# Softplus summed on TensorE, GpSimd's products and LayerNorm scalings at other places, weights quantised in two parts

## The diff under test

- The state (1, 1) leaves AHEAD_STATES: its dA goes through the PSUM banks.
- sp_lost leaves VectorE. 1 + e is written to SBUF (sp_one), and TensorE adds -(1 + e), 1, e, ln(1 + e) and relu(v) in five matmuls, at an earlier place.
- GpSimd does the h_quant product ahead of the hC of the chunk before, and the LayerNorm scaling of p behind hC of chunk 6. VectorE does f_res behind the scan of (6, 1), and the statistics of f ahead of the scan of (7, 0).
- Gate and up weights are quantised first, between the steps of the first two tiles of x; down weights and the tap weights come behind, and are turned in the third iteration. The loads of gate and up weights are four in place of six.

```diff
-    AHEAD_STATES = [(1, 1), (2, 0), (2, 1), (3, 0), (4, 0)]
+    AHEAD_STATES = [(2, 0), (2, 1), (3, 0), (4, 0)]
...
+                self.fresh = self.head if i != FIRST + 1 else None
...
 GpSimd, iteration
-                    if c == 7 and k.norm:
-                        layer_norm(p_mv, p_rstd, p_shift, 0, TS, "p", norms(i))
+                    if c == 0 and k.end:
+                        a, b = k.end
+                        by_block(h_xn[:, a:b], h_q[:, a:b], h_sc[:, a:b], (b - a) * HB, "h_round", feeds(i - 3), "h_quant")
...
                     if k.has_chunk(c - 1):
                         hC_chunk(k, c - 1)
-                    if c == 0 and k.end:
-                        a, b = k.end
-                        by_block(h_xn[:, a:b], h_q[:, a:b], h_sc[:, a:b], (b - a) * HB, "h_round", feeds(i - 3), "h_quant")
...
+                    if c == 7 and k.norm:
+                        layer_norm(p_mv, p_rstd, p_shift, 0, TS, "p", norms(i))
                     if c == 7 and k.start:
                         layer_norm(f_mv, f_rstd, f_shift, *k.start, "f", feeds(i))
...
 GpSimd, quantize
+                a, b = tiles(FIRST)
                 pool.wait_ge(S["wq_inv"], 1)
+                weight_blocks(w_inv, 0).then_inc(S["wq_norm"], 1)
+                by_block(x_xn[:, a:b], f_n[:, a:b], x_inv[:, a:b], (b - a) * XB, "x_inv", 1, "x_norm")
+                pool.wait_ge(S["wq_inv"], 2)
+                weight_blocks(w_inv, 1).then_inc(S["wq_norm"], 1)
                 pool.wait_ge(S["wq_round"], 1)
+                weight_blocks(w_sc, 0).then_inc(S["wq_ok"], 1)
+                by_block(x_xn[:, a:b], x_q[:, a:b], x_sc[:, a:b], (b - a) * XB, "x_round", 1, "x_quant")
+                pool.wait_ge(S["wq_round"], 2)
+                weight_blocks(w_sc, 1).then_inc(S["wq_ok"], 1)
...
 ScalarE, iteration
                 dA_ahead(k, 4, 0)
+                dA(k, 1, 1)
                 dA(k, 3, 1)
...
-                dA(k, 5, 1)
                 if k.prep:
-
                     act.wait_ge(S["sp_exp"], pr)
                     act.wait_ge(S["sp_relu"], pr)
-                    nc.scalar.activation(a_ps[:], sp_exp[:], ACT.Identity, bias=1.0).then_inc(S["sp_one"], 1)
+                    nc.scalar.activation(sp_one[:], sp_exp[:], ACT.Identity, bias=1.0).then_inc(S["sp_one"], 1)
                     nc.scalar.activation(sp_ln[:], sp_exp[:], ACT.Ln, bias=1.0).then_inc(S["sp_ln"], 1)
+                dA(k, 5, 1)
                 if k.end:
-                    for q in range(NF):
-                        hidden_piece(k, q)
-
-
+                    hidden_piece(k, 0)
+                    hidden_piece(k, 1)
                 dA(k, 6, 0)
-                dA(k, 6, 1)
                 if k.prep:
                     act.wait_ge(S["dt_sum"], pr)
                     nc.scalar.copy(dt[1 - par][:], a_ps[:]).then_inc(S["dt_ok"], 1)
+                if k.end:
+                    hidden_piece(k, 2)
+                dA(k, 6, 1)
...
                 dA(k, NC, 0)
-                dA_ahead(k, NC + 1, 1)
                 dA_ahead(k, NC + 2, 0)
...
 VectorE, iteration
-                if k.prep:
-
-                    dve.wait_ge(S["sp_one"], pr)
-                    nc.vector.scalar_tensor_tensor(sp_lost[:], a_ps[:], -1.0, sp_exp[:], ALU.add, ALU.subtract
-                                                   ).then_inc(S["sp_lost"], 1)
...
+                scan_state(k, 6, 1)
                 if k.end:
 
                     ea, eb = k.end
...
                     last.then_inc(S["f_res"], 1)
-                scan_state(k, 6, 1)
...
-                scan_state(k, 7, 0)
-                dBx_chunk(k, 8)
-                if k.body:
-                    add_big(h_xn[:, ba:bb], h_m[:, ba:bb], h_q[:, ba:bb], "h", BF)
                 if k.start:
...
                     stats(fx[n], f_bn, f_mv, sa, sb, "f", feeds(i))
+                scan_state(k, 7, 0)
+                dBx_chunk(k, 8)
                 if k.body:
+                    add_big(h_xn[:, ba:bb], h_m[:, ba:bb], h_q[:, ba:bb], "h", BF)
                     take_big(h_m[:, ba:bb], h_q[:, ba:bb], "h", BF)
...
 TensorE, iteration
+                if k.prep:
+
+                    pe.wait_ge(S["sp_one"], pr)
+                    pe.wait_ge(S["sp_ln"], pr)
+                    nc.tensor.matmul(a_ps[:].rearrange(flat), minus_ident[:], sp_one[:].rearrange(flat), start=True, stop=False)
+                    nc.tensor.matmul(a_ps[:].rearrange(flat), ones[:, 0:P], ones[:], start=False, stop=False)
+                    for term in (sp_exp, sp_ln, sp_relu):
+                        last = nc.tensor.matmul(a_ps[:].rearrange(flat), ident[:], term[:].rearrange(flat),
+                                                start=False, stop=term is sp_relu)
+                    last.then_inc(S["dt_sum"], 1)
                 if k.end:
                     pe.wait_ge(S["h_evac"], (feeds(i - 3) - 1) * NF + 1)
                     hidden_piece(k, 2)
```

More of the change, by code:

```diff
@@ L55, in macaron_mamba_kernel @@
     CHUNKS = NSEQ * NC
-    ZEROS = 1 + CN + len(AHEAD_STATES)
+    ZEROS = 2 + CN + len(AHEAD_STATES)
     LN_EXP = "natural_log_exp_and_others"
@@ L119, in macaron_mamba_kernel @@
         w_m = h_m[:].rearrange(tokens)[:, 0:WCOLS]
-        in_tap = up[:].rearrange(tokens)[:, 0:NH * TAPS * DM].rearrange("p (k d) -> p k d", d=DM)
+        WPARTS = ((slice(0, 2 * NF * DM), slice(0, 2 * NF * DM // QB)), (slice(2 * NF * DM, WCOLS), slice(2 * NF * DM // QB, WCOLS // QB)))
         hqT = sb("hqT", [P, NF, NT * P])
@@ L131, in macaron_mamba_kernel @@
         nT = sb("nT", [P, TAPS - 1 + L])
-        sp_abs, sp_exp, sp_ln, sp_relu, sp_lost = (sb(f"sp_{n}", [P, NH, L]) for n in ("abs", "exp", "ln", "relu", "lost"))
+        sp_abs, sp_exp, sp_ln, sp_relu, sp_one = (sb(f"sp_{n}", [P, NH, L]) for n in ("abs", "exp", "ln", "relu", "one"))
+        ones = sb("ones", [1, HL])
         xc = [sb(f"xc{k}", [P, NH, L]) for k in range(2)]
@@ L143, in macaron_mamba_kernel @@
         hC = [sb(f"hC{k}", [P, CN, NH, L]) for k in range(RING)]
+        in_tap = hC[0][:].rearrange("p c a b -> p (c a b)")[:, 0:NH * TAPS * DM].rearrange("p (k d) -> p k d", d=DM)
         y3 = sb("y3", [P, TS, DI])
@@ L157, in macaron_mamba_kernel @@
         names = """
-        in_w proj misc x_in y_out
+        in_w in_wd proj misc x_in y_out
         ident_z ident_ok zeros taps wq_amax wq_scd wq_inv wq_sc wq_norm wq_mag wq_t wq_round wq_ok wt_ps wt_sb
@@ L164, in macaron_mamba_kernel @@
         p_bn p_stats p_var p_rstd p_neg p_shift p_norm n_trans n_evac z_ps conv_ps xc_ok zs_ok bc_ps bc_ok bc_out
-        dt_ps sp_abs sp_relu sp_exp sp_one sp_ln sp_lost dt_sum dt_ok dtx_ok
+        dt_ps sp_abs sp_relu sp_exp sp_one sp_ln dt_sum dt_ok dtx_ok
         BC_in0 BC_in1 BC_in2 BC_in3 dA_ok dA_early dBx_ok scan_ok hC_ok y_acc y3_ok y3_trans y3_evac o_ps x2_ok
@@ L247, in plain_weights, with gate_weights, other_weights @@
                 yield inT[:, NH * TAPS + c, :]
+        def gate_weights():
+            for g in range(2):
+                yield wguT[:, g, :]
+        def other_weights():
             for c in range(NH * TAPS):
                 yield inT[:, c, :]
-        def quantized_weights():
-            for g in range(2):
-                yield wguT[:, g, :]
             for c, (_, n) in enumerate(FCH):
                 yield wdT[0:n, c, :]
-        PLAIN = len(list(plain_weights()))
-        TURNED = PLAIN + len(list(quantized_weights()))
+        PLAIN = 3 * NH
+        GATED = PLAIN + 2
+        TURNED = GATED + NH * TAPS + NF
         flat = "p a b -> p (a b)"
@@ L277, in _ @@
             sp.wait_ge(S["w_zero"], 1)
+            whole, rest = FI // P, FI % P
             for k, w in enumerate((w_gate, w_up)):
[L279 to L282, removed]
+                at, end = k * NF * DM, (k * NF + whole) * DM
+                sp.dma_start(w_raw[:, at:end].rearrange("p (c d) -> p c d", d=DM),
+                             w[0:whole * P, :].rearrange("(c p) d -> p c d", p=P)).then_inc(S["in_w"], 16)
+                sp.dma_start(w_raw[0:rest, end:end + DM], w[whole * P:, :]).then_inc(S["in_w"], 16)
+            sp.dma_start(w_raw[:, 2 * NF * DM:], w_down).then_inc(S["in_wd"], 16)
             def store(s):
@@ L333, in _ @@
             nc.gpsimd.memset(nT[:, 0:TAPS - 1], 0.0).then_inc(S["zeros"], 1)
+            nc.gpsimd.memset(ones[:], 1.0).then_inc(S["zeros"], 1)
             pool.wait_ge(S["half_ok"], 3)
@@ L363, in iteration @@
                 for c in range(NC):
-                    if c == 7 and k.norm:
-                        layer_norm(p_mv, p_rstd, p_shift, 0, TS, "p", norms(i))
-                    if c == 6 and k.head:
-                        a, b = k.head
+                    if c == 0 and k.end:
+                        a, b = k.end
+                        by_block(h_xn[:, a:b], h_q[:, a:b], h_sc[:, a:b], (b - a) * HB, "h_round", feeds(i - 3), "h_quant")
+                    if c == 6 and k.fresh:
+                        a, b = k.fresh
```

(79 more changed lines are left out.)

## The program it belongs to

```python
def fp4_quant_dequant(x):                    # blocks of 16 along the last axis
    scale = jnp.maximum(jnp.max(jnp.abs(xb), axis=-1, keepdims=True) / 6.0, 1e-12)
    return GRID[jnp.searchsorted(MID, jnp.abs(xb / scale))] * jnp.sign(xb) * scale

def ffn(x):                                  # 128 -> 352 -> 128
    return fp4_linear(silu(fp4_linear(x, w_gate)) * fp4_linear(x, w_up), w_down)

def mamba(x):
    xi, z = jnp.split(x @ in_proj_w.T, 2, axis=-1)
    xc = silu(causal_depthwise_conv(xi, 4 taps) + conv_b)
    dt_raw, B, C = split(xc @ x_proj_w.T)    # 1, 16 and 16 columns
    dt = jax.nn.softplus(dt_raw @ dt_proj_w.T + dt_proj_b)
    dA, dBx = jnp.exp(dt * A), (dt * xc) * B
    h[t] = dA[t] * h[t - 1] + dBx[t]         # for each of 256 channels and 16 states
    y = sum over the states of h * C, + xc * D
    return (y * silu(z)) @ out_proj_w.T

x = x + 0.5 * ffn(layernorm(x))
x = x + mamba(layernorm(x))
x = x + 0.5 * ffn(layernorm(x))
```

## Baseline

| | before |
| --- | --- |
| median of 3 runs | 810.62 us (808.64 to 811.05) |
| profiled execution | 809.93 us, span 807.9 us |
| VectorE (DVE) busy | 718.8 us, 89% of the span |
| GpSimd (POOL) busy | 563.5 us, 70% |
| TensorE (PE) busy | 577.5 us, 71% |
| ScalarE (ACT) busy | 525.3 us, 65% |
| VectorE busy in 200 to 400 us | 198.23 of 200 us |
| GpSimd busy in 200 to 400 us | 158.86 of 200 us |
| VectorE busy in 0 to 80 us | 34.3 of 80 us |

### Its profile

How to read it: one execution, slowest core, us unless ns; L and a number is a source line. 1 busy time by engine, 2 the same in 40 slices (tenths; PEclk the granted TensorE clock), 3 DMA queues, 4 the chain that set the end, 5 groups by cost and what they waited for, 6 DMA issues and landing times. The chain is left out here.

```text
span 807.9 us, 9307 instructions
## 1 busy us (share of the span) xinstructions
PE 577.5 (71%) x2903; PEld 441.9 (55%) x2903; DVE 718.8 (89%) x1025; ACT 525.3 (65%) x1158; POOL 563.5 (70%) x380
## 2 busy tenths in 40 slices
PE   2657778787776768587787677785887858666555
PEld 1344556565554647465565556574756647555443
DVE  6342989999999999999999999999999998999742
ACT  3454867677776676867767766768677666764442
POOL 3341769686868777777868687777787786877532
PEclk9868888889898979899898979798989889887675
DMA  3004241524141413332332414233333224430000
GB/s 82 0 7 142 77 163 55 162 75 143 60 157 52 161 63 107 116 107 105 92 94 76 148 53 150 74 107 110 107 104 114 65 80 131 151 101 18 7 13 13
DMA packets 30093, 73.54 MB, mean 91 GB/s; under 512 B 3324, under 2 KB 13661, under 8 KB 30045
## 3 DMA queue, kind: packets, MB, share of 16 engines
q1 hardware_dynamic: 29056, 72.53, 28.0%
q10 hardware_dynamic: 988, 0.43, 0.2%
HBM read 70.33 MB, written 2.62 MB: 90 GB/s over the span
## 5 line engine op out<-in xcount | busy, mean ns | idle before, releaser
L358 POOL TENSOR_TENSOR hC<-hs,BC 128x1024 f32<-128x1024 f32 x128 | 359.8, 2811 | 30.5 <-DVE hs L670 29.2
L670 DVE TENSOR_TENSOR_SCAN hs<-dA_ps,dBx 128x512 f32<-128x512 f32 x176 | 211.2, 1207 | 5.8 <-ACT dA_ps L440 5.6
L440 ACT ACTIVATE dA_ps<-dt,negA 128x255 f32<-128x255 f32 x352 | 151.9, 467 | 56.7 <-DVE hs L670 56.4
L833 PE MATMUL y_ps<-ident,hC 128*128 128x128 f32 x1024 | 144.6, 288 | 17.0 <-POOL hC L358 16.7
L650 DVE TENSOR_TENSOR dBx<-BC,dtx_ps 128x1024 f32<-128x1024 f32 x128 | 152.7, 1193 | 0.0
L833 PEld LDWEIGHTS y_ps<-ident,hC 128*128 128x128 f32 x1024 | 125.8, 150 | 31.7 <-POOL hC L358 22.4
L670 DVE TENSOR_TENSOR_SCAN hs<-dA_sb,dBx 128x512 f32<-128x512 f32 x80 | 110.0, 1407 | 0.0
L847 PE MATMUL f_ps<-wguT,xqT 128*128 128x352 f32 x64 | 35.7, 649 | 63.0 <-ACT xc L497 63.0
L350 POOL TENSOR_TENSOR x_xn<-x_q,x_sc 128x256 f32<-128x256 f32 (+1 forms) x22 | 18.1, 821 | 84.3 <-DVE x_q L591 82.5
L854 PE MATMUL f_ps<-ident,h_xn 128*128 128x128 f32 (+1 forms) x128 | 24.4, 301 | 65.6 <-ACT hqT L475 51.4
L875 PE MATMUL a_ps<-nT,inT 128*128 128x256 f32 x256 | 70.5, 437 | 0.0
(11 more groups left out here) (144 smaller groups left out, 1193.8 us busy)
## 6 DMA issues: line engine op xcount, KB each, us to landing
BC<-bc_rows SPq DMA_DIRECT2D x64, 1024.0 KB, 6.1
fx<-in_L_attn_x_dram SPq DMA_DIRECT2D x16, 128.0 KB, 2.1
out_dram<-yo SPq DMA_DIRECT2D x16, 128.0 KB, 1.9
bc_rows<-bc SPq DMA_DIRECT2D x16, 32.0 KB, 1.5
in_raw<-in_L_attn_in_proj_w_dram ACTq DMA_DIRECT2D x1, 256.0 KB
sg<-in_L_ffn_w_down_dram SPq DMA_DIRECT2D x1, 176.0 KB, 3.2
sg<-in_L_ffn_w_gate_dram SPq DMA_DIRECT2D x2, 64.0 KB, 3.4
op_raw<-n_L_attn_out_proj_w_dram ACTq DMA_DIRECT2D x1, 128.0 KB
```

The source lines that it names most:

```text
L358: nc.gpsimd.tensor_tensor(hC[b][:], hs[b][:], C.unsqueeze(2).to_broadcast([P, CN, NH, L]), ALU.mult).then_inc(S["hC_ok"], 1)
L440: last = nc.scalar.activation(dst[:, hh, 1:L], dt[p][:, hh, 1:L], ACT.Exp, scale=negA[:, hh, s:s + 1])
L670: nc.vector.tensor_tensor_scan(hs[s][:, j].rearrange(flat), dA.rearrange(flat), dBx[c % 2][:, j].rearrange(flat), 0.0, ALU.mult, ALU.add). ...
L833: last = nc.tensor.matmul(y_ps[:, t, hh * P:(hh + 1) * P], hC[c % RING][:, j, hh, t * P:(t + 1) * P], ident[:], is_transpose=True, start=F ...
```

## Measured

New time over old: 1.0502, so slower.

The kernel after takes 850.33 us (median of 4 runs, 847.09 to 854.03), the kernel before in the same comparison 809.8 us: ratio 1.0502, 95% interval 1.0452 to 1.0551. The forecast was 782 us.

The account below looks back on a forecast made before the run. The prediction took VectorE to bound the kernel from about 84 to 755 us and summed 810.6 - 10 (sp_lost) - 3 (state (1,1)) - 11 (collisions) - 5 (start) to about 782 us, range 768 to 797 us.

Parts of the forecast that it names:

- VectorE bounds, so what leaves it shortens the iteration: Scanning stage, about 84 to 755 us: work taken off VectorE, or stalls removed, shortens each of about 15 full iterations.
- The state (1,1) gives 3 us, as its scan is shorter from PSUM: VectorE's scan of state (1,1): 1207 ns from PSUM in place of 1433 ns from SBUF, about 3 us in all.
- The two further matmuls lie off the path: Softplus sum on TensorE: two added matmuls of 512 columns were claimed off the path, with no cost counted.
- sp_lost gives 10 us of VectorE: Softplus part on VectorE: dropping sp_lost saves about 0.6 us for each of 16 sequences, about 10 us.
- fewer collisions with GpSimd 11 us: x_inv and the h_q rounding no longer held by GpSimd's hC: about 28 us in full, counted as 11 us.
- The start gives 5 us: Kernel start: first gate matmul no longer waits behind all weights; some 7 us go, 2 come back, so 5 us.
- The strongest way to the other side: Twelve dA through two banks delay ScalarE; VectorE waits 1.2 us, GpSimd costs 1 us per iteration: near 815 us; slower: 0.03.

## Looking back

### Why the prediction was wrong

The kernel after took 850.3 us in place of 809.8. **The main cause** is the smallest-looking part of the change: state (1,1) now takes its dA, the exponential that ScalarE makes for its scan, through the two PSUM banks. With that part alone put into the kernel before, the time went from 809.5 to 854.0 us; with it alone taken out of the kernel after, from 850.3 to 799.4 us, below the kernel before. In the banks, dA(4,1) must wait for the scan of (1,1) (1.34 us in the kernel after, 3.05 us with the part alone), and dA(1,1) adds 0.85 us in front of it. Both stand ahead of ScalarE's silu of z and of the convolution (its result is xc). All of the next sequence's preparation hangs on these: gate matmuls, softplus, dt, down matmuls, and the normalisation that feeds the next convolution. With (4,1) given an SBUF tile, which ends that wait, and (1,1) left in the banks, the kernel took 828.6 us, so 21.7 of the 50.9 us came back. The other 29 us were not taken apart.

Among kernels that differ in the states in the banks alone, TensorE's idle time ahead of the gate matmuls goes with the measured times. The first three rows are one such group, the last two another:

| kernel | TensorE idle until xc, 16 times | time |
| --- | --- | --- |
| after, (1,1) back in SBUF | 41.2 us | 799.4 us |
| after, (4,1) in SBUF too | 69.9 us | 828.6 us |
| after | 93.6 us | 850.3 us |
| before (old sum) | 63.0 us | 809.8 us |
| before, (1,1) moved alone (old sum) | 126.5 us | 854.0 us |

It doesn't rank kernels in which the sum or ScalarE's calls around it differ. With two of the sum's five matmuls left out and (1,1) in the banks the idle time was 91.0 us, nearly that of the kernel after, and the time 794.9 us; with ScalarE's old order around the sum they were 92.6 and 874.7 us. So the late silu is one link of a chain, from xc over the softplus sum to the copy of dt, and the length of the whole chain counts. In the kernel after, undoing either of the two parts, the late silu or the longer sum, was enough to get below the kernel before. Of the two only the state was tried in the kernel before, and there it was enough to make it slower.

ScalarE handles its queue in order. The Trainium skill says so too, in "PSUM — Partial Sum Buffer", section "Engine vs sequencer instructions", which calls the queues of ScalarE, VectorE and GpSimd strict FIFO. The trace agrees: the silu of z, whose inputs TensorE had finished by 262.78 - 6.44 = 256.34 us, started at 261.30 us, right behind dA(4,1) and the 1.28 us table load.

Point by point:

- *VectorE bounds, so what leaves it shortens the iteration: this step failed.* It held for the kernel before, where VectorE was 99% busy from 200 to 400 us, but the spare time beside it was small. The preparation of the next sequence is a second loop, nearly as long. VectorE's busy time fell by 32.5 us, and its waits for dA rose by 67.4 us. With the sum cut to three matmuls VectorE was busy only 187.6 of the 200 us from 200 to 400 us, and late in the scanning stage an iteration still took 44.35 us, as in the kernel before (44.44). The copy of dt had been ready only about 1 us before VectorE used it, in its product dt * xc (dtx), 277.66 + 0.59 against 279.30 us; that was in the trace of the kernel before and should have bounded the gain:

```profile
277.66 0.59 ACT L543 COPY dt<-a_ps 128x512 f32<-128x512 f32 x1 [3.19 <-PE a_ps L958]
...
279.30 0.67 DVE L764 TENSOR_TENSOR dtx_ps<-a_ps,xc 128x512 f32<-128x512 f32 x1
```

- *The state (1,1) gives 3 us, as its scan is shorter from PSUM: this term had the wrong sign.* What was priced was the scan itself (right: 1206 ns from PSUM in the kernel after), not which earlier scan each later dA in the banks would then wait for. Measured: plus 44.5 us alone.
- *The two further matmuls lie off the path: failed as well.* With the sum cut from five matmuls to three at its new place, the kernel took 794.9 us, 55 us less, and the sixteen sums together took about 51 us in place of 102. Each iteration's down matmuls and copy of dt wait for the sum.
- *sp_lost gives 10 us of VectorE, and fewer collisions with GpSimd 11 us: both right as work taken off VectorE, the second too small.* From 200 to 600 us x_inv (one small VectorE operation) fell from 1.56 to 0.18 us on the mean, and the h_q rounding of 128x1408 from 2.28 to 1.62 us: 2.0 us an iteration. Neither came out as time, as VectorE was no longer what bound. In the trace before, x_inv ended 0.03 us after the GpSimd product beside it (hC). The Trainium skill, "SBUF — State Buffer", section "Who interferes with whom", says that beside a VectorE instruction in a mode with two ports whoever issues first gets the shared pair for the whole instruction, and the other is blocked. The trace agrees in that x_inv ended with the product; in which mode it ran no row shows.
- *The start gives 5 us:* 3.8 us at the first scan. The first gate matmul came 7.1 us earlier, as forecast. With (1,1) back in SBUF the first scan began at 84.36 us, where before it was 84.02, so that kernel gained nothing there.
- *The strongest way to the other side* was that twelve dA through two banks make ScalarE late, that VectorE waits 1.2 us more in each iteration with dA(5,1) behind the softplus, and that GpSimd's moved products cost another 1 us: 815 us. It named the right engine and part, and the wait at (5,1) did come, with 1.61 us; but dA(5,1) back at its old place gave nothing, with its neighbours alone (874.7 us) or with the sum too (855.8 us). It did not look at the silu, on which the next preparation hangs. The whole case of a slower kernel had a chance of 0.03.

Not tried: both repairs together, (1,1) in SBUF and the sum cut. The gains of 50.9 and 55 us can't be added: with (1,1) back VectorE was busy 191.82 and 193.18 of 200 us in two stretches, so of some 662 us of scanning only about 25 us of idle time are left (an estimate from these figures). Not tried either: the five matmuls alone in the kernel before.

### What to carry to other kernels

When a tile moves into a shared ring of buffers, every later user of the ring gets another predecessor; list the new pairs and ask what stands behind each wait in that engine's program order. An engine that is 99% busy may have a second loop only a microsecond shorter beside it: look for how long each result had been ready when the busy engine took it, and until that loop is shortened too take no more gain an iteration than that. When moving a wait only turns it into another wait of the same size, look upstream for the cause; follow the chain back to the first event that is later than it was.

### What the runs showed of the hardware

A longer idle stretch of TensorE did not only cost its own length. The granted clock, in the kernel after (the gap before the gate matmuls, and the matmuls) and then with (1,1) back in SBUF, each as start:end, length, busy us of PE, PEld, DVE, ACT and POOL, PEclk, DMA:

```profile
257.00:262.70 5.70, 0.00 (x0) 0.00 (x0) 5.70 (x9) 4.33 (x9) 4.79 (x3) 0.50 0.46 148
...
262.80:268.40 5.60, 5.60 (x12) 3.43 (x13) 5.60 (x6) 2.14 (x6) 4.62 (x2) 0.61 0.00 0
```

```profile
345.50:347.40 1.90, 0.00 (x1) 0.00 (x0) 1.90 (x2) 1.89 (x5) 1.90 (x2) 1.00 0.45 138
...
347.40:351.10 3.70, 3.65 (x12) 2.30 (x13) 3.70 (x5) 2.21 (x6) 2.66 (x1) 1.00 0.00 0
```

After the idle 6.44 us the clock was 1.2 GHz (0.50; the 0.61 is a mean over both levels: the first pair of matmuls took 1.51 us and the last 0.76), and the gate and up matmuls of three tiles took 5.8 us. After an idle 1.94 us it had stayed at 2.4 GHz (1.00), and the same matmuls took 3.7 us. So 6.44 - 1.94 = 4.5 us more of idle time went with an end of this stage that was 6.6 us later.

This is part of what (1,1) back in SBUF gave, and not what made the kernel after slower than the kernel before, whose gate matmuls mostly ran at the lower clock too:

```profile
342.20:346.50 4.30, 4.28 (x8) 2.55 (x9) 4.30 (x5) 1.38 (x4) 4.10 (x2) 0.50 0.00 0
```

Of the ten iterations with three tiles at this place the stage took 5.3 to 6.2 us in nine before (3.8 us in one) and 5.4 to 6.7 us in all ten after. With (1,1) back it took 3.7 us in six, behind idle times of 1.65 to 2.36 us, and 5.0 to 6.7 us in four, behind 3.21 to 4.36 us. With (4,1) in SBUF and (1,1) in the banks it took 5.6 to 6.7 us in all ten. Six times some 2.1 us are 13 of the 50.9 us, an estimate from these rows; that the rest hangs on the clock was not shown.
